# VectorE works on two groups at a time in a graph layer with residual and layer norm

## The chip, the cores and the metric

The kernel runs on one core of a Trainium2 chip. The metric is device time in microseconds (us), the median of three runs. One execution was also taken with the hardware profiler; its records are the trace that this text reads.

A core has five engines with an instruction queue each, which run their queues strictly in order and meet through semaphores: TensorE (PE, with weight loads as PEld), VectorE (DVE), ScalarE (ACT), GpSimd (POOL) and SyncE (SP, which here issues loads and stores). TensorE writes into PSUM, which has eight banks of 2 KB for each of 128 partitions; the other memory is SBUF.

## The reference

There are 100,000 nodes with 128 features (`x`) and 50,000 edges from `src` to `dst`. For every edge the features of one end are projected, and the messages are summed at the other end; the result is added to `x`, and each row is normalised.

```
edge_index = jnp.stack([src, dst])
row, col = (edge_index[0], edge_index[1])
messages = jnp.einsum('ei,oi->eo', x[col], W) + b
out = jax.ops.segment_sum(messages * agg_weight, row, num_segments=x.shape[0])
x = _layernorm(x + out, axis=-1)      # (x - mean) / sqrt(var + 1e-5)
```

## The kernel before

Two stages follow each other. The first (to about 250 us) sorts the edges by node into 411 lists of at most 128 edges each, and is not touched. The second, which the change is about, goes over the nodes in 196 groups of 512 (`GA`; 128 partitions by 4 nodes), and works on several groups at once, each engine in its own written order. For group g:

- POOL gathers the rows of `x` that the lists of the group name, one indirect DMA for each list, into one of 36 places of `xg` (L544). A list starts in one group and can reach into the next. A list waits until the sums of the group eight back of its last one are done (`AHEAD`, L539 to L543).
- VectorE splits the gathered f32 rows into three bf16 parts, so that TensorE can add them exactly (`select`, L982): `rest` is the row less its upper half (L988), `xl` what is left after the next half (L993). Between the two it writes for each list a selection matrix `sel` (L990), a comparison of the edges' nodes with a row of numbers. `lead` says how many groups `select` runs ahead: 4 at first, then up to 6.
- TensorE sums the three parts by selection into bank `AGG` (`aggregate`, L705, products L712, L714, L716); for an odd group it also counts the degrees of the pair (L726).
- ScalarE copies the sums to `aggT` (L1104) and, for an odd group, casts the pair's degrees to `deg` (L1107).
- TensorE projects, two groups behind its sums (`project`, L730): for an even group first the bias by the degrees for both groups of the pair (L739), then four f32 products of `aggT` with the weights (L742), into one of the four `OUT` banks.
- VectorE adds `x` to `OUT` (`add_x`, L999) and takes mean and variance of each row (`moments`, two statistics instructions, L1006).
- ScalarE takes the square root for two groups at once, when the odd one's statistics are there (`spread_of`, L1112), VectorE inverts it and forms the shift (`invert` L1012, `recentre` L1017), and ScalarE normalises the group in four instructions (`normalise`, L1119).
- SP stores the result (L452) and loads the next `x` (L416).

ScalarE's order is `rounds([(keep_sums, 0), (spread_of, 3), (normalise, 5)])` (L1122): in round i it copies the sums of group i, takes the root for groups i-4 and i-3 where i is even, and normalises group i-5. TensorE's is `rounds([(aggregate, 0), (project, 2)])` (L746). VectorE's order is written out in the loop of L1035 to L1043. Neither ScalarE's, TensorE's, POOL's nor SP's order is changed. "Pair p" is used below for the groups 2p and 2p+1.

## Time and profile before

| | before |
|---|---|
| median of 3 runs | 807.73 us (806.84 to 808.74) |
| profiled execution | 807.73 us, span 806.0 us |
| busy share PE, DVE, ACT, POOL | 92%, 92%, 80%, 67% |
| granted TensorE clock, mean | 0.994 |
| DMA packets, bytes | 79478, 139.06 MB |

The span is what the profile's records cover; the rest of the execution's time, 1.7 us, lies around it. The busy share counts only instructions at work, not the waits nor the time in which an engine issues something: POOL's 67% leaves out the time between one gather and the next. In a line of a timeline stand the start, the time taken, the engine, the line of the kernel, the operation and what it writes and reads; "x4" after it says that four instructions of the line follow each other, and the brackets hold the idle time of the engine before it and what ended it.

### The profile page before, as it was taken

The page shows a single profiled execution, that of the slowest core. Times are in us where ns is not written, and L with a number is a line of the kernel's source. Part 1 is how long each engine was busy: PE and PEld are TensorE (multiplying, and loading weights), DVE is VectorE, ACT ScalarE, POOL GpSimd, SP SyncE. Part 2 cuts the span into 40 slices and gives each one's busy share as a digit, 9 for nine tenths or more (in the row PEclk, how much of TensorE's full clock was granted, in tenths as well). Part 3 has the DMA queues.
Part 4 walks back from the last instruction along what each step waited for, and adds up shares of the span by engine and source line. Part 5 has one row for each costly group of instructions (what it writes and reads, how often), then busy time and mean ns, then how long its engine had stood idle before and what let it go on. Part 6 is the DMA issues. An engine that isn't in the chain of part 4 may idle for free.

```text
span 806.0 us, 23159 instructions
## 1 busy us (share of the span) xinstructions
PE 742.2 (92%) x8023; PEld 542.2 (67%) x8025; DVE 743.0 (92%) x2452; ACT 641.0 (80%) x1603; POOL 538.6 (67%) x552
## 2 busy tenths in 40 slices
PE   3889999999999989999899999999999999999995
PEld 3845555555554768777777777777777777777784
DVE  7989898898997799999999999999999999999996
ACT  0157787878781479898898988989989988998998
POOL 3036666666645777777777777777777777777760
PEclk9999999999999999999999999999999999999999
DMA  2001111111131278778778778778878877877884
GB/s 81 2 28 41 29 42 31 39 42 30 54 103 47 78 210 258 240 240 262 229 246 256 241 240 248 235 232 256 251 221 263 250 230 245 249 244 237 249 256 166
DMA packets 79478, 139.06 MB, mean 173 GB/s; under 512 B 18294, under 2 KB 19330, under 8 KB 79362
## 3 DMA queue, kind: packets, MB, share of 16 engines
q1 hardware_dynamic: 62466, 110.49, 41.1%
q0 software_dynamic: 16896, 27.09, 14.6%
q8 instruction: 65, 1.06, 0.5%
q14 instruction: 51, 0.42, 0.2%
HBM read 85.64 MB, written 51.87 MB: 171 GB/s over the span
## 4 chain that ended last, share of the span: by engine, by line
PE 36%; DVE 30%; issue 12%; POOL 10%; ACT 6%; DMA 5%; ACTq 0%; SPq 0%; DVEq 0%; POOLq 0%
PE bank L742 12%; POOL xg L544 10%; DVE oh_s L896 6%; DMA xg<-in_x,table 5%; DVE oh_t L898 4%; DVE stats L1006 4%; PE bank L712 4%; PE bank L716 4%; PE bank L714 4%; DVE sel L990 3%; PE bank L675 3%; DVE rest L988 3%; ACT y L1119 2%; PE bank L726 2%; ACT same_hi L1066 2%
## 5 line engine op out<-in xcount | busy, mean ns | idle before, releaser
L544 POOL DMA_INDIRECT xg<-in_x,table x411 | 409.9, 997 | 135.2 <-issue 103.7
L1119 ACT ACTIVATE y<-h,shift,rstd 128x128 f32<-128x128 f32 x778 | 319.1, 481 | 17.0 <-DVE shift L1017 16.9
L742 PE MATMUL bank<-wT,aggT 128*128 128x128 f32 x1568 | 227.9, 289 | 0.0
L742 PEld LDWEIGHTS bank<-wT,aggT 128*128 128x128 f32 x1568 | 190.6, 192 | 28.8 <-issue 13.8
L714 PE MATMUL bank<-sel,rest 128*128 128x397 bf16 (+52 forms) x720 | 186.5, 261 | 0.0
L712 PE MATMUL bank<-sel,xg 128*128 128x397 bf16 (+52 forms) x720 | 178.8, 262 | 1.9 <-DVE xl L993 1.8
L716 PE MATMUL bank<-sel,xl 128*128 128x397 bf16 (+52 forms) x720 | 177.3, 261 | 0.0
L501 POOL DMA_INDIRECT place_scratch<-word_col,place_row x117 | 121.3, 1037 | 73.5 <-issue 40.5
L1006 DVE BATCH_NORM_STATS2 stats<-h 128x6 f32<-128x256 f32 x392 | 147.8, 417 | 0.2
L999 DVE TENSOR_TENSOR h<-bank,xt 128x512 f32<-128x512 f32 x196 | 133.6, 682 | 7.1 <-PE bank L742 6.5
L1104 ACT COPY aggT<-bank 128x512 f32<-128x512 f32 x196 | 110.5, 564 | 24.0 <-PE bank L716 24.0
L990 DVE TENSOR_SCALAR sel<-iota_win,table 128x397 bf16<-128x397 f16 (+1 forms) x411 | 119.8, 335 | 0.0
L675 PE MATMUL bank<-oh_t,oh_s 128*128 128x411 bf16 x548 | 110.3, 342 | 6.0 <-ACT oh_s L1086 0.8
L988 DVE TENSOR_TENSOR rest<-xg 128x256 f32<-128x256 f32 (+1 forms) x196 | 84.0, 429 | 17.5 <-DMA xg<-in_x,table 16.9
L896 DVE TENSOR_SCALAR oh_s<-iota_nb,slot,word_col 128x128 bf16<-128x128 f16 x274 | 93.7, 342 | 0.1
L1086 ACT ACTIVATE oh_s<-oh_s,ratio_col 128x128 bf16<-128x128 bf16 x274 | 88.6, 393 | 3.0 <-DVE oh_s L896 1.9
L898 DVE TENSOR_SCALAR oh_t<-iota_nb,t_now 128x411 bf16<-128x411 f16 x274 | 90.0, 328 | 0.0
L712 PEld LDWEIGHTS bank<-sel,xg 128*128 128x128 bf16 x720 | 70.9, 98 | 19.5 <-DVE xl L993 2.0
L993 DVE TENSOR_TENSOR xl<-rest 128x256 bf16<-128x256 f32 (+1 forms) x196 | 83.3, 425 | 0.0
L714 PEld LDWEIGHTS bank<-sel,rest 128*128 128x128 bf16 x720 | 70.0, 98 | 18.7 <-issue 0.3
L716 PEld LDWEIGHTS bank<-sel,xl 128*128 128x128 bf16 x720 | 70.0, 97 | 16.7 <-issue 0.3
L675 PEld LDWEIGHTS bank<-oh_t,oh_s 128*128 128x128 bf16 x548 | 48.0, 97 | 48.7 <-DVE oh_s L896 12.3
(155 smaller groups left out, 741.1 us busy)
## 6 DMA issues: line engine op xcount, KB each, us to landing
xt<-in_x SPq DMA_DIRECT2D x195, 256.0 KB
out<-y SPq DMA_DIRECT2D x195, 256.0 KB, 2.6
xg<-in_x,table POOLq DMA_INDIRECT x411
hi_row<-hi_scratch SPq DMA_DIRECT2D x50, 128.0 KB
place_scratch<-word_col,place_row POOLq DMA_INDIRECT x117
place_scratch<-scattered SPq DMA_DIRECT2D x1, 411.0 KB, 3.8
scattered<-place_scratch SPq DMA_DIRECT2D x1, 411.0 KB, 3.0
xt<-in_src SPq DMA_DIRECT2D x1, 192.0 KB
```

Of the source, the lines that this page charges most:

```text
L544: nc.gpsimd.indirect_dma_start(out=xg[:, XG_HOME[k]], out_offset=None, in_=x, in_offset=bass.IndirectOffsetOnAxis(ap=table[:, k, 0:1], axis=0)
L675: last = nc.tensor.matmul(TABLES[w][:, 0:NB], hot, oh_t[:, no % RING], start=(no == 0), stop=False, skip_group_check=True)
L712: nc.tensor.matmul(AGG[q][:, nodes], top[:, xg_at, :, 1], sel[:, at, cols], start=(i == 0), stop=False, skip_group_check=True)
L714: nc.tensor.matmul(AGG[q][:, nodes], middle[:, at, :, 1], sel[:, at, cols], start=False, stop=False, skip_group_check=True)
L716: last = nc.tensor.matmul(AGG[q][:, nodes], xl[:, at], sel[:, at, cols], start=False, stop=(i == len(lists) - 1), skip_group_check=True)
L742: last = nc.tensor.matmul(OUT[u % RO][:, nodes[j]], aggT[:, u % RO, nodes[j]], wT[:], start=False, stop=True, skip_group_check=True)
L896: V.tensor_scalar(oh_s1[:, no % RING], iota_nb[:, 0:P], slot[:, q, i:i + 1], w1_col[:, k * BC + i:k * BC + i + 1], ALU.is_equal, ALU.mult) ...
L898: V.tensor_scalar(oh_t[:, no % RING], iota_nb[:], t_now[:, q, i:i + 1], None, ALU.is_equal).then_inc(s_oh, 1)
L990: V.tensor_scalar(sel[:, XS_HOME[k], 0:WIDTH[k]], iota_win[:, WIN[k]:WIN[k] + WIDTH[k]], table[:, k, 1:2], None, ALU.is_equal).then_inc(s_ ...
L999: V.tensor_tensor(h[:, u].rearrange("p j d -> p (j d)"), OUT[u % RO][:], xt[:, u].rearrange("p j d -> p (j d)"), ALU.add).then_inc(s_h, 1)
L1006: V.bn_stats(stats[:, u, j:j + 2].rearrange("p two f -> p (two f)"), h[:, u, j:j + 2].rearrange("p two d -> p d two")).then_inc(s_stats, 1)
L1119: nc.scalar.activation(y[:, u, j], h[:, u, j], ACT.Identity, bias=shift[:, u, j:j + 1], scale=rstd[:, u, j:j + 1]).then_inc(s_y, 1)
```

## The change

VectorE's second stage goes over 98 pairs of groups instead of 196 groups. One `add_x` adds both groups of a pair, over two PSUM banks that now lie side by side in one tensor (`bank_pair`), once both are projected and both loads of `x` are there. One `select` splits the lists of both groups in one `rest` and one `xl` instruction; the selection matrices stay one for each list. `select` leads by 2 pairs at first and then by 3. `invert` and `recentre` are one step, which now stands right behind the pair's add. The four statistics of a pair stand together behind the split. The places of `xg` and of the split parts are given out by pairs, and the latter are 26 instead of 24. TensorE's sums wait for the split of the pair.

```diff
+    PAIR = [CLASS[g] + CLASS[g + 1] for g in range(0, GA, 2)]
-        for mine in CLASS:
+        for mine in PAIR:
-    XS = 24
+    XS = 26
...
-        bank = [ctx.enter_context(nc.psum_tensor(f"bank{i}", [P, 512], f32)) for i in range(8)]
+        bank_pair = [ctx.enter_context(nc.psum_tensor(f"bank_pair{i}", [P, 2, 512], f32)) for i in range(4)]
+        bank = [bank_pair[i // 2][:, i % 2] for i in range(8)]
+        OUT_PAIR = bank_pair[1::2]
...
-                        need = max(XG_FREED[g], LAST_OF[k] - AHEAD + 1)
+                        need = max(XG_FREED[g // 2], LAST_OF[k] - AHEAD + 1)
-                    pe.wait_ge(s_lower, g + 1)
+                    pe.wait_ge(s_lower, g // 2 + 1)
...
-                def select(g, u, n):
-                    mine = CLASS[g]
+                def select(p):
+                    mine = PAIR[p]
                     into = slice(XS_HOME[mine[0]], XS_HOME[mine[-1]] + 1)
                     rows = slice(XG_HOME[mine[0]], XG_HOME[mine[-1]] + 1)
-                    at_least(dve, s_agg, (XS_FREED[g] + 1) // 2 * 2)
-                    dve.wait_ge(s_land[g % LANDS], 16 * sum(len(CLASS[i]) for i in range(g % LANDS, g + 1, LANDS)))
+                    at_least(dve, s_agg, (XS_FREED[p] + 1) // 2 * 2)
+                    for g in (2 * p, 2 * p + 1):
+                        dve.wait_ge(s_land[g % LANDS], 16 * sum(len(CLASS[i]) for i in range(g % LANDS, g + 1, LANDS)))
                     V.tensor_tensor(rest[:, into], xg[:, rows], top[:, rows, :, 1], ALU.subtract).then_inc(s_upper, 1)
...
-                def add_x(g, u, n):
-                    dve.wait_ge(s_out, g + 1)
-                    dve.wait_ge(s_x[u], 16 * n + 16)
-                    at_least(dve, s_y, 4 * g - 4 * R + 4)
-                    V.tensor_tensor(h[:, u].rearrange("p j d -> p (j d)"), OUT[u % RO][:],
-                                    xt[:, u].rearrange("p j d -> p (j d)"), ALU.add).then_inc(s_h, 1)
+                def add_x(p):
+                    u, n = 2 * p % R, 2 * p // R
+                    dve.wait_ge(s_out, 2 * p + 2)
+                    for both in (u, u + 1):
+                        dve.wait_ge(s_x[both], 16 * n + 16)
+                    at_least(dve, s_y, 4 * (2 * p + 1) - 4 * R + 4)
+                    V.tensor_tensor(h[:, u:u + 2].rearrange("p g j d -> p (g j d)"), OUT_PAIR[p % 2][:].rearrange("p g n -> p (g n)"),
+                                    xt[:, u:u + 2].rearrange("p g j d -> p (g j d)"), ALU.add).then_inc(s_h, 2)
...
-                lead = lambda g: min(6, 4 + g // 4)
-                for g in range(lead(0)):
-                    one(select, g)
-                for g in range(GA + 1):
-                    one(add_x, g)
-                    for ahead in range(g + lead(g), g + 1 + lead(g + 1)):
-                        one(select, ahead)
-                    one(moments, g)
-                    if g == GA - 1:
-                        normalise_rest(g - 2)
-                    one(invert, g - 1)
-                    one(recentre, g - 1)
+                pairs = GA // 2
+                lead = lambda p: min(3, 2 + p // 2)
+                for p in range(lead(0)):
+                    select(p)
+                for p in range(pairs):
+                    add_x(p)
+                    if p:
+                        invert(p - 1)
+                    for ahead in range(p + lead(p), min(p + 1 + lead(p + 1), pairs)):
+                        select(ahead)
+                    for g in (2 * p, 2 * p + 1):
+                        moments(g, g % R, g // R)
+                normalise_rest(GA - 3)
+                invert(pairs - 1)
```

VectorE's queue in the middle of the second stage, before: from an odd group's add (`h`) over the split of a group six further on (`rest`, `sel`, `xl`) and the odd group's statistics to the add of the next even group and its split.

```order
L999 TENSOR_TENSOR h<-bank,xt 128x512
L988 TENSOR_TENSOR rest<-xg 128x256
L990 TENSOR_SCALAR sel<-iota_win,table 128x396
L990 TENSOR_SCALAR sel<-iota_win,table 128x397
L993 TENSOR_TENSOR xl<-rest 128x256
L1006 BN_STATS stats<-h 128x6 x2
L999 TENSOR_TENSOR h<-bank,xt 128x512
L988 TENSOR_TENSOR rest<-xg 128x384
```

The same place in VectorE's queue now: one add for the pair, the reciprocal and shift of the pair before, the split of a pair three further on, all four statistics, and the next pair's add.

```order
L1005 TENSOR_TENSOR h<-bank_pair,xt 128x1024
L1018 RECIPROCAL rstd<-std 128x8
L1020 SCALAR_TENSOR_TENSOR shift<-stats,rstd 128x8
L992 TENSOR_TENSOR rest<-xg 128x512
L994 TENSOR_SCALAR sel<-iota_win,table 128x397
L994 TENSOR_SCALAR sel<-iota_win,table 128x396
L994 TENSOR_SCALAR sel<-iota_win,table 128x397
L994 TENSOR_SCALAR sel<-iota_win,table 128x396
L997 TENSOR_TENSOR xl<-rest 128x512
L1012 BN_STATS stats<-h 128x6 x4
L1005 TENSOR_TENSOR h<-bank_pair,xt 128x1024
```

Between the add that ends a pair and that pair's last statistics stood the split of one group; now the split of two, the reciprocal and shift, and the first group's statistics stand there.

The end of VectorE's queue before: the last two adds, with the reciprocal and shift of the pair before between them, the last statistics, and VectorE's share of the last normalisations (`y`).

```order
L999 TENSOR_TENSOR h<-bank,xt 128x512
L1006 BN_STATS stats<-h 128x6 x2
L1012 RECIPROCAL rstd<-std 128x8
L1017 SCALAR_TENSOR_TENSOR shift<-stats,rstd 128x8
L999 TENSOR_TENSOR h<-bank,xt 128x512
L1006 BN_STATS stats<-h 128x6 x2
L1025 TENSOR_SCALAR y<-h,rstd,shift 128x128 x2
L1012 RECIPROCAL rstd<-std 128x8
L1017 SCALAR_TENSOR_TENSOR shift<-stats,rstd 128x8
L1025 TENSOR_SCALAR y<-h,rstd,shift 128x128 x4
```

The end of VectorE's queue now, from the last pair's add on.

```order
L1005 TENSOR_TENSOR h<-bank_pair,xt 128x1024
L1018 RECIPROCAL rstd<-std 128x8
L1020 SCALAR_TENSOR_TENSOR shift<-stats,rstd 128x8
L1012 BN_STATS stats<-h 128x6 x4
L1028 TENSOR_SCALAR y<-h,rstd,shift 128x128 x2
L1018 RECIPROCAL rstd<-std 128x8
L1020 SCALAR_TENSOR_TENSOR shift<-stats,rstd 128x8
L1028 TENSOR_SCALAR y<-h,rstd,shift 128x128 x4
```

Behind the last add there are now four statistics and one reciprocal with its shift more than the two statistics that stood there before.

## Rows read from the trace of the kernel before

**Rows 1.** The page: span and busy time by engine.

```profile
span 806.0 us, 23159 instructions
...
PE 742.2 (92%) x8023; PEld 542.2 (67%) x8025; DVE 743.0 (92%) x2452; ACT 641.0 (80%) x1603; POOL 538.6 (67%) x552
```

**Rows 2.** Groups by line, POOL: busy us, mean ns | idle before, its releasers.

```profile
L544 POOL DMA_INDIRECT xg<-in_x,table x411 | 409.9, 997 | 135.2 <-issue 103.7 <-PE bank L716 21.3 <-DVE table L917 10.1
```

**Rows 3.** Line 544 on POOL: ns min/median/max, first and last start.

```profile
L544 POOL DMA_INDIRECT xg<-in_x,table x411: 947/952/1402, 247.7 to 781.8; - x137
```

**Rows 4.** Waits of POOL, 270 to 806 us: total, times, longest.

```profile
POOL xg L544 <- PE bank L716: 21.3, 70, 0.3
```

**Rows 5.** VectorE's timeline over two groups, 544 to 562 us.

```profile
547.18 0.19 DVE L1012 RECIPROCAL rstd<-std 128x8 f32<-128x8 f32 x1
...
547.51 0.69 DVE L999 TENSOR_TENSOR h<-bank,xt 128x512 f32<-128x512 f32 x1
548.12 0.41 DVE L988 TENSOR_TENSOR rest<-xg 128x256 f32<-128x256 f32 x1
548.46 0.55 DVE L990 TENSOR_SCALAR sel<-iota_win,table 128x397 bf16<-128x397 f16 x2
548.92 0.42 DVE L993 TENSOR_TENSOR xl<-rest 128x256 bf16<-128x256 f32 x1
549.25 0.76 DVE L1006 BATCH_NORM_STATS2 stats<-h 128x6 f32<-128x256 f32 x2
...
555.66 0.55 DVE L988 TENSOR_TENSOR rest<-xg 128x384 f32<-128x384 f32 x1
```

**Rows 6.** Timeline of all engines, 444 to 450 us.

```profile
444.29 0.75 DVE L1006 BATCH_NORM_STATS2 stats<-h 128x6 f32<-128x256 f32 x2
...
444.96 0.67 DVE L999 TENSOR_TENSOR h<-bank,xt 128x512 f32<-128x512 f32 x1
445.07 0.30 ACT L1112 ACTIVATE std<-stats,eps 128x8 f32<-128x8 f32 x1 [0.32 <-DVE stats L1006]
...
447.29 0.57 ACT L1107 CAST deg<-bank 64x512 bf16<-64x512 f32 x1
...
447.96 0.40 PE L739 MATMUL bank<-b,deg 32*128 32x128 bf16 x8 [0.94 <-ACT aggT L1104]
```

**Rows 7.** The same, 448 to 455 us: the odd group's projection.

```profile
450.94 1.16 PE L742 MATMUL bank<-wT,aggT 128*128 128x128 f32 x8
```

**Rows 8.** TensorE's timeline, 544 to 562 us: two odd projections.

```profile
545.64 1.16 PE L742 MATMUL bank<-wT,aggT 128*128 128x128 f32 x8
...
550.81 1.16 PE L742 MATMUL bank<-wT,aggT 128*128 128x128 f32 x8
```

**Rows 9.** TensorE's timeline: degree products behind gaps.

```profile
301.66 0.40 PE L739 MATMUL bank<-b,deg 32*128 32x128 bf16 x8 [1.81 <-ACT aggT L1104]
...
651.33 0.40 PE L739 MATMUL bank<-b,deg 32*128 32x128 bf16 x8 [1.58 <-ACT aggT L1104]
...
739.05 0.40 PE L739 MATMUL bank<-b,deg 32*128 32x128 bf16 x8 [1.80 <-ACT aggT L1104]
```

**Rows 10.** Stretches behind gaps: PE, PEld, DVE, ACT, POOL, clock, DMA, GB/s.

```profile
651.30:655.90 4.60, 4.57 (x37) 3.31 (x38) 4.60 (x14) 4.27 (x12) 3.61 (x4) 0.64 0.86 253
739.00:744.00 5.00, 4.95 (x53) 4.15 (x54) 4.97 (x16) 4.68 (x12) 3.98 (x4) 1.00 0.84 251
```

**Rows 11.** VectorE's timeline: the start, behind the clock's fall, the end.

```profile
261.14 0.43 DVE L988 TENSOR_TENSOR rest<-xg 128x256 f32<-128x256 f32 x1 [1.23 <-DMA xg<-in_x,table]
...
287.73 0.69 DVE L999 TENSOR_TENSOR h<-bank,xt 128x512 f32<-128x512 f32 x1
...
657.06 0.69 DVE L999 TENSOR_TENSOR h<-bank,xt 128x512 f32<-128x512 f32 x1 [0.63 <-PE bank L742]
...
799.40 0.69 DVE L999 TENSOR_TENSOR h<-bank,xt 128x512 f32<-128x512 f32 x1
```

More of the change, by code:

```diff
@@ L991, in select @@
                                         table[:, k, 1:2], None, ALU.is_equal).then_inc(s_sel, 1)
-                    dve.wait_ge(s_upper, g + 1)
+                    dve.wait_ge(s_upper, p + 1)
                     V.tensor_tensor(xl[:, into], rest[:, into], middle[:, into, :, 1], ALU.subtract).then_inc(s_lower, 1)
-                def add_x(g, u, n):
-                    dve.wait_ge(s_out, g + 1)
-                    dve.wait_ge(s_x[u], 16 * n + 16)
-                    at_least(dve, s_y, 4 * g - 4 * R + 4)
-                    V.tensor_tensor(h[:, u].rearrange("p j d -> p (j d)"), OUT[u % RO][:],
-                                    xt[:, u].rearrange("p j d -> p (j d)"), ALU.add).then_inc(s_h, 1)
+                def add_x(p):
[6 more added lines that the diff above has]
+                                    xt[:, u:u + 2].rearrange("p g j d -> p (g j d)"), ALU.add).then_inc(s_h, 2)
                 def moments(g, u, n):
@@ L1007, in moments, with invert @@
                                    h[:, u, j:j + 2].rearrange("p two d -> p d two")).then_inc(s_stats, 1)
-                def invert(g, u, n):
-                    if u % 2:
-                        dve.wait_ge(s_std, g // 2 + 1)
-                        V.reciprocal(rstd[:, u - 1:u + 1], std[:, u - 1:u + 1]).then_inc(s_rstd, 1)
-                def recentre(g, u, n):
-                    if u % 2:
-                        dve.wait_ge(s_rstd, g // 2 * 2 + 1)
-                        V.scalar_tensor_tensor(shift[:, u - 1:u + 1], stats[:, u - 1:u + 1, :, 1], -1.0, rstd[:, u - 1:u + 1],
-                                               ALU.mult, ALU.mult).then_inc(s_rstd, 1)
+                def invert(p):
+                    u = 2 * p % R
+                    dve.wait_ge(s_std, p + 1)
+                    V.reciprocal(rstd[:, u:u + 2], std[:, u:u + 2]).then_inc(s_rstd, 1)
+                    dve.wait_ge(s_rstd, 2 * p + 1)
+                    V.scalar_tensor_tensor(shift[:, u:u + 2], stats[:, u:u + 2, :, 1], -1.0, rstd[:, u:u + 2],
+                                           ALU.mult, ALU.mult).then_inc(s_rstd, 1)
                 def normalise_rest(g):
@@ L1026, in normalise_rest @@
                                         ).then_inc(s_y_dve, 1)
-                def one(stage, g):
-                    if 0 <= g < GA:
-                        stage(g, g % R, g // R)
-                lead = lambda g: min(6, 4 + g // 4)
-                for g in range(lead(0)):
-                    one(select, g)
-                for g in range(GA + 1):
-                    one(add_x, g)
-                    for ahead in range(g + lead(g), g + 1 + lead(g + 1)):
-                        one(select, ahead)
-                    one(moments, g)
-                    if g == GA - 1:
-                        normalise_rest(g - 2)
-                    one(invert, g - 1)
-                    one(recentre, g - 1)
+                pairs = GA // 2
[12 more added lines that the diff above has]
+                invert(pairs - 1)
                 for g in range(GA - 2, GA):
```

## The prediction

> **What bounds the kernel now.** I read four views, in this order: the busy shares, POOL's gathers and their waits, the timelines of VectorE, ScalarE and TensorE over a few groups, and the clock by stretches.
>
> The shares [rows 1] show VectorE and TensorE both at 92% of the span, which names two bounds and so none. POOL's gathers decide. The first starts at 247.7 and the last of 411 at 781.8, with a mean of 997 ns and 135.2 us idle before them in all, of which 10.1 stand before the first: 125 / 410 = 0.30 us each [rows 2, 3]. The longest wait of any gather for TensorE is 0.3 us, no longer than that gap [rows 4]. POOL thus runs without a pause from 247.7 to about 783, 23 us before the end, at 1.30 us a gather. With 411 lists in 98 pairs of groups (79 pairs with four, 19 with five, by the kernel's tables) that is 4.19 x 1.30 = 5.45 us a pair. Check: the add of group 7 starts at 287.73 and that of group 195 at 799.40 [rows 11], which is 511.67 / 94 = 5.44 us a pair.
>
> The others are hardly faster. TensorE, undisturbed, needs 5.17 us from one odd projection to the next [rows 8]. VectorE's instructions follow each other without a gap for long stretches [rows 5]. So nothing may become 0.3 us a pair slower without setting the time.
>
> Beside the engines there is a loop between them, and its slack is what the change touches. ScalarE works in a fixed order: the copy of an even group's sums, the square root for the odd group's statistics three groups back, four normalisations, the next copy, the degree cast, four normalisations. The root waits for VectorE, and all behind it waits too. [rows 6] show it once with nothing else in the way: the odd group's statistics end at 445.04 (444.29 + 0.75), the root starts at 445.07, four normalisations and the copy follow, the cast stands at 447.29, and TensorE, idle for 0.94 us, gets the degrees at 447.96. It then projects the even group, sums the next odd one with its degrees, and projects that: the last product starts at 450.94 and ends at 452.10 [rows 7]. From the end of the statistics to the end of the projection that VectorE's add waits for: 452.10 - 445.04 = 7.06 us. This projection is of the group four further on (two pairs). Before the change VectorE needs, from the odd group's add to the end of its statistics, the add 0.61, a split 0.34 + 0.46 + 0.33 = 1.13 and two statistics 0.75 [rows 5, 6], together 2.5. The loop is 2.5 + 7.06 + 0.03 = 9.6 us for two pairs, 4.8 a pair: below POOL's 5.45, so it costs nothing.
>
> **The change part by part.** Fixed prices first. A split over 256 numbers occupies VectorE for 0.34 us, one over 384 lasts 0.14 longer [rows 5]. So 128 numbers cost 0.135 us, 256 cost 0.27, and about 0.07 an instruction is fixed. Merging two adds, two splits of each kind into one removes three instructions a pair: 3 x 0.07 = 0.2 us of VectorE. POOL hides that: VectorE would then only wait longer for gathers.
>
> The merged instructions have no row. An add over 1024 numbers and two banks lies between 0.61 (one half alone) and 1.22 (two halves); I take 0.61 + 4 x 0.135 = 1.15, nearest to the upper row. The split over 512 is 0.34 + 0.27 = 0.61, its second step 0.33 + 0.27 = 0.60. Four selections are 4 x 0.23 = 0.92. So a split of a pair with four lists is 2.13, with five 0.74 + 1.15 + 0.74 = 2.63, and 2.23 on the mean.
>
> The order counts for more. A pair now runs: add, reciprocal and shift of the pair before (0.33 from 547.18 to 547.51 [rows 5]), the whole split of a later pair, then all four statistics (0.67 + 0.75 = 1.42). The odd group's statistics, for which ScalarE waits, end at 1.15 + 0.33 + 2.23 + 1.42 = 5.13 us behind the start of the add, and no longer at 2.5. ScalarE's and TensorE's order is not changed, so the rest of the loop is the same 7.06. The loop is 5.13 + 7.06 + 0.03 = 12.22 us for two pairs, **6.11 us a pair**. That is above POOL (5.45), TensorE (5.17) and VectorE (5.05, as the next instruction starts 0.08 ahead of the last statistics' end), and it becomes the bound. What waits: VectorE about 1.0 us a pair at its add, for the second projection, and behind the add stand the shift, the split and the statistics, so TensorE and ScalarE wait for them in turn; ScalarE for the statistics, TensorE 6.11 - 5.17 = 0.9 us a pair for the degree cast. POOL will stop at times at its limit of eight groups ahead; at 5.45 of 6.11 us it has room. A split now waits for both groups' gathers: eight groups are 24 us at the new pace, of which some 12 lie between a split and its sums, so 12 are left, in which POOL issues nine gathers.
>
> The other edits cost nothing. The places for selections grow from 24 to 26, and by the tables the gathers' limits are the same for all 411 lists. The wait for two loads instead of one is covered: the loads are issued eight groups ahead. The reciprocal now comes right behind the add, and its root is ready 0.35 us behind the statistics, under the add's 1.15.
>
> Start: the first pairs need both groups' gathers. Pair 1 can be split from 261.14 [rows 11] on, until 263.4; TensorE's pair (5.17 and the last product's tail, 5.3) puts the first add at 268.7. It is followed by a split with five lists and four statistics (5.2); the split ends at 272.5, and the second add stands at 277.8. Behind it stand two splits, so its statistics end at 285.0. The third add is at 286.8, the fourth (pair 3, groups 6 and 7) at 285.0 + 7.09 = 292.1. In the kernel before, group 7 was added at 287.73: 4.4 us are lost there.
>
> Sum: 94 pairs x 6.11 = 574.3; the last turn of the loop has no split left (-2.2). Last add at 292.1 + 574.3 - 2.2 = 864.2. Behind the last add there were 806.0 - 799.4 = 6.6 us; the pair's statistics end 2.9 instead of 1.4 us behind it, so 8.1. Span 872.3. The profiled execution took 807.73 for a span of 806.0 [rows 1], and the median shown is that same 807.73; with these 1.7 us: 874.0.
>
> TensorE's clock adds a little. Between 300 and 780 us there are eight gaps of 1.4 us or more ahead of the degree products, the first before 301.66 and the last before 739.05 [rows 9]; behind one, the 1.58 us before 651.33, the granted clock fell from its upper level, 2.4 GHz, towards the lower, 1.2 GHz (a mean of 0.64 over the stretch), behind the other seven, of up to 1.82 us, it did not (for the last see [rows 10]). After the fall VectorE's add came at 657.06 [rows 11], where the 452.10 - 447.96 = 4.14 us of [rows 6, 7] would have it at 651.33 + 4.14 + 0.03 = 655.50: 1.56 us. From the start above (gaps between adds of 5.3 and some 6.9) every second pair would have a gap of about 1.6: 47 of them, one in eight with a fall, 6 x 1.56 = 9 us, of which half reaches the end, since two such loops run interleaved: 5 us. **Forecast: 879 us.**
>
> **Rivals.** *The clock falls at every long gap.* Then each turn of the loop is 1.56 longer: 13.8 for two pairs, 6.9 a pair, 94 x 0.78 = 73 more: 948 us. For it: the fall at 651. Against it: seven gaps of the same size without one. The Trainium skill, "TensorE: Matmul & The Clock Gate", section "A second HAM failure mode: psum-queue depth-cycling", says that short idles between groups of matmuls, if frequent, make the clock swing to and fro; by it this rival would be the likely one. Seven of eight gaps here speak against it.
>
> *Not slower.* The place is ScalarE's root. If the loop closes in less than 2 x 5.44 = 10.9 us, 1.3 below my sum, POOL keeps setting the pace. Then the price is the gathers' alone: 809 us (the tail's 1.5 longer) at 997 ns each; with less VectorE work beside them the gathers may come down to their shortest, 0.947 [rows 3], 411 x 0.05 = 20 less, 789 us. For it: VectorE is 92% busy and gets 0.2 us a pair back, ScalarE's wait for its root is now only 0.32 us and TensorE has such a gap only at times [rows 6, 9]. Against it: each step of the 7.06 stands in one row of an order that isn't changed.
> The Trainium skill, "VectorE: DVE Perf Modes", section on the TRN2 errata, says that a fixed latency is paid per instruction and that few large tiles are better than many small; the rows' 0.07 us agrees, and by that alone the sum would be 98 x 0.2 = 20 us less than before, 788.
>
> **How the numbers follow.** Forecast 0.80, clock at every gap 0.07, not slower 0.13 (0.09 faster, 0.04 the same). For the likeliest case the loop's part on VectorE lies between 4.6 (the add at its lower bound) and 5.3 and the rest between 6.9 and 7.2, 11.5 to 12.5 for two pairs, 5.75 to 6.25 a pair: 94 x 0.36 = 34 less to 94 x 0.14 = 13 more, and with no fall at all or some thirty 840 to 910 us. The range leaves out the two rivals, with 0.20 together, and goes a little beyond these ends, 832 to 912. A difference under 0.2% (1.6 us) can't be told from none here. Faster 0.09, same 0.04, slower 0.87.
>
> **What would show it.** In the changed profile: VectorE waiting for L742's product ahead of nearly every add, about 1 us each; ScalarE's root waiting for the statistics by over 1 us a pair; TensorE waiting about 0.9 us a pair for ScalarE at the degree products; adds 6.1 us apart on the mean; POOL with waits on TensorE's sums longer than 0.3; three instructions less a pair, the add near 1.2 us. Wrong would be: POOL still without a pause, or adds 5.4 us apart.

## The result: 930 us, slower by 15%

The changed kernel took 930.27 us, the median of 12 runs (922.83 to 946.16); the kernel before, run beside it, 806.64 (803.29 to 808.74). The ratio is 1.151, with an interval from 1.148 to 1.155 (disturbed executions are left out of the ratio, so it is not quite the quotient of the medians). The forecast was 879 us and the range ended at 912: direction right, size wrong by 51 us. The profiled execution took 928.07 us for a span of 926.3. First its page: the span, the busy time by engine and TensorE's granted clock in 40 slices (tenths of full speed).

```profile
span 926.3 us, 22777 instructions
PE 780.9 (84%) x8023; PEld 566.2 (61%) x8025; DVE 733.9 (79%) x2158; ACT 641.6 (69%) x1603; POOL 567.0 (61%) x552
...
PEclk9979999999999888898999999999998999898798
```

Every share is lower than in [rows 1], although VectorE and ScalarE have about the same work: they wait. TensorE's busy time rose by 39 us with the same 8023 products, POOL's by 28 with the same gathers. In nine of the 40 slices the clock stands at 8, in two at 7.

Next the waits from 300 to 900 us: who waits for whom, us in total, times, longest us.

```profile
DVE h L1005 <- issue: 126.7, 62, 5.0
...
ACT std L1113 <- DVE stats L1012: 99.8, 87, 2.1
PE bank_pair L742 <- ACT aggT L1105: 90.1, 54, 2.7
POOL xg L547 <- PE bank_pair L719: 87.3, 65, 3.4
```

This is the ring that the prediction named: VectorE's add (the row calls the reason "issue", but it starts 0.1 us behind the projection), ScalarE's root for the statistics, TensorE for the degrees. POOL, which no wait for TensorE held for more than 0.3 us before [rows 4], now waits up to 3.4 us for sums. It is no longer what sets the pace.

One turn of the ring, undisturbed, in the timeline from 500 to 516 us (start, duration, engine, line; the idle time before it in brackets):

```profile
502.44 1.41 DVE L1012 BATCH_NORM_STATS2 stats<-h 128x6 f32<-128x256 f32 x4
...
503.89 0.30 ACT L1113 ACTIVATE std<-stats,eps 128x8 f32<-128x8 f32 x1 [1.30 <-DVE stats L1012]
...
504.89 1.23 DVE L1005 TENSOR_TENSOR h<-bank_pair,xt 128x1024 f32<-128x1024 f32 x1 [1.04 <-issue]
...
506.11 0.58 ACT L1108 CAST deg<-bank_pair 64x512 bf16<-64x512 f32 x1
...
506.79 0.40 PE L742 MATMUL bank_pair<-b,deg 32*128 32x128 bf16 x8 [0.90 <-ACT aggT L1105]
...
509.79 1.16 PE L745 MATMUL bank_pair<-wT,aggT 128*128 128x128 f32 x8
...
511.04 1.23 DVE L1005 TENSOR_TENSOR h<-bank_pair,xt 128x1024 f32<-128x1024 f32 x1 [0.92 <-issue]
```

The statistics end at 503.85, the root follows 0.04 later, the cast and the degree products follow, the odd projection ends at 509.79 + 1.16 = 510.95, and the add starts at 511.04. From the end of the statistics to the end of the projection: 7.10 us (forecast 7.06, from [rows 6, 7]). From the add at 504.89 to this one: 511.04 - 504.89 = 6.15 us (forecast 6.11).

But not every turn is like that. The same rows between 376 and 398 us:

```profile
379.39 1.20 DVE L1005 TENSOR_TENSOR h<-bank_pair,xt 128x1024 f32<-128x1024 f32 x1
...
382.39 0.42 PE L742 MATMUL bank_pair<-b,deg 32*128 32x128 bf16 x8 [2.14 <-ACT aggT L1105]
382.75 2.08 PE L745 MATMUL bank_pair<-wT,aggT 128*128 128x128 f32 x8
...
386.92 1.16 PE L745 MATMUL bank_pair<-wT,aggT 128*128 128x128 f32 x8
...
388.17 1.23 DVE L1005 TENSOR_TENSOR h<-bank_pair,xt 128x1024 f32<-128x1024 f32 x1 [3.27 <-issue]
...
393.35 1.23 DVE L1005 TENSOR_TENSOR h<-bank_pair,xt 128x1024 f32<-128x1024 f32 x1
```

And the clock just behind the gap, and over two longer stretches (the columns are those of [rows 10]; the third from the end is the granted clock):

```profile
382.00:386.00 4.00, 3.61 (x22) 2.96 (x23) 2.90 (x9) 3.38 (x10) 3.04 (x3) 0.58 0.78 217
320.00:380.00 60.00, 52.19 (x473) 39.76 (x472) 45.27 (x117) 41.83 (x103) 37.71 (x36) 0.89 0.60 186
500.00:560.00 60.00, 50.24 (x519) 39.75 (x520) 51.24 (x130) 46.17 (x116) 43.07 (x40) 1.00 0.67 211
```

TensorE was idle for 2.14 us, and the first eight products of the projection then last 2.08 us instead of 1.16: the clock is at 0.58 of full speed, close to the lower of its two levels (1.2 of 2.4 GHz). From the degree products to the end of the odd projection it takes 386.92 + 1.16 - 382.39 = 5.69 us, where [rows 6, 7] have 4.14. Two pairs take 393.35 - 379.39 = 13.96 us here, mostly 12.3 to 12.4 where the clock stays up, and 12.9 with a split of five lists. From 500 to 560 us it stays up, and VectorE is busy for 51 us of 60; from 320 to 380 us it stands at 0.89 on the mean, and VectorE does 45 us of work. Between 296 and 916 us I count 23 such falls; behind 21 of them the add comes about 1.6 us late, behind two (311 and 874 us) 3.0.

### The profile page after: what moved, and what is told of

Read it like the earlier page. It is cut to its first block and busy times, and to the rows that moved or that the text cites. A ratio compares the mean times of both kernels' runs of the same rounds, so it can differ in the third digit from the quotient of the medians.

```text
span 926.3 us, 22777 instructions
## 1 busy us (share of the span) xinstructions
PE 780.9 (84%) x8023; PEld 566.2 (61%) x8025; DVE 733.9 (79%) x2158; ACT 641.6 (69%) x1603; POOL 567.0 (61%) x552
## 3 DMA queue, kind: packets, MB, share of 16 engines
q8 instruction: 65, 1.06, 0.5%
## 5 line engine op out<-in xcount | busy, mean ns | idle before, releaser
L547 POOL DMA_INDIRECT xg<-in_x,table x411 | 438.5, 1067 | 214.2 <-issue 114.0
L745 PE MATMUL bank_pair<-wT,aggT 128*128 128x128 f32 x1568 | 242.7, 301 | 0.0
L1005 DVE TENSOR_TENSOR h<-bank_pair,xt 128x1024 f32<-128x1024 f32 x98 | 119.8, 1222 | 148.5 <-issue 148.0
L745 PEld LDWEIGHTS bank_pair<-wT,aggT 128*128 128x128 f32 x1568 | 203.3, 203 | 31.0 <-issue 13.0
L715 PE MATMUL bank_pair<-sel,xg 128*128 128x397 bf16 (+52 forms) x720 | 189.0, 275 | 9.5 <-DVE xl L997 9.5
L717 PE MATMUL bank_pair<-sel,rest 128*128 128x397 bf16 (+52 forms) x720 | 196.0, 274 | 0.0
L719 PE MATMUL bank_pair<-sel,xl 128*128 128x397 bf16 (+52 forms) x720 | 186.4, 273 | 0.0
L1105 ACT COPY aggT<-bank_pair 128x512 f32<-128x512 f32 x196 | 111.2, 567 | 33.9 <-PE bank_pair L719 33.7
L678 PE MATMUL bank_pair<-oh_t,oh_s 128*128 128x411 bf16 x548 | 110.2, 342 | 6.0 <-ACT oh_s L1087 0.8
L715 PEld LDWEIGHTS bank_pair<-sel,xg 128*128 128x128 bf16 x720 | 74.6, 104 | 30.0 <-DVE xl L997 10.2
L717 PEld LDWEIGHTS bank_pair<-sel,rest 128*128 128x128 bf16 x720 | 73.6, 103 | 22.7 <-issue 2.5
```

What stands on the lines that cost most here:

```text
L547: nc.gpsimd.indirect_dma_start(out=xg[:, XG_HOME[k]], out_offset=None, in_=x, in_offset=bass.IndirectOffsetOnAxis(ap=table[:, k, 0:1], axis=0)
L678: last = nc.tensor.matmul(TABLES[w][:, 0:NB], hot, oh_t[:, no % RING], start=(no == 0), stop=False, skip_group_check=True)
L715: nc.tensor.matmul(AGG[q][:, nodes], top[:, xg_at, :, 1], sel[:, at, cols], start=(i == 0), stop=False, skip_group_check=True)
L717: nc.tensor.matmul(AGG[q][:, nodes], middle[:, at, :, 1], sel[:, at, cols], start=False, stop=False, skip_group_check=True)
L719: last = nc.tensor.matmul(AGG[q][:, nodes], xl[:, at], sel[:, at, cols], start=False, stop=(i == len(lists) - 1), skip_group_check=True)
L745: last = nc.tensor.matmul(OUT[u % RO][:, nodes[j]], aggT[:, u % RO, nodes[j]], wT[:], start=False, stop=True, skip_group_check=True)
```

## The experiments

Three questions: is the ring what costs the time, and through which part of the new order (theory A: the statistics behind the split); do the clock's falls make up what the forecast missed (theory C); and what is left over when the ring is opened. "Before" is the kernel before, run on the same chip.

### Putting the statistics ahead of the split

```
 add_x(p)
 if p:
     invert(p - 1)
-for ahead in range(p + lead(p), ...):
-    select(ahead)
 for g in (2 * p, 2 * p + 1):
     moments(g, g % R, g // R)
+for ahead in range(p + lead(p), ...):
+    select(ahead)
```

> The kernel after, with VectorE's four statistics ahead of the split instead of behind it (add, reciprocal and shift, statistics, split). Theory A (the loop over the statistics): from the add's start to the statistics' end VectorE now needs 1.15 + 0.33 + 1.42 = 2.9 us, the loop is 2.9 + 7.1 = 10.0 us for two pairs, 5.0 a pair, under POOL's pace. Then POOL sets it again: 411 gathers from 247.7 on and some 25 us behind the last: 808 to 815 us if a gather takes the 997 ns of before, about 836 if it keeps the 1067 ns of the kernel after. Theory B (the wide instructions and the wait for whole pairs cost the time, wherever the statistics stand): over 880 us. Waits of ScalarE's root for the statistics: A well under 1 us a pair, B over 1.

Measured: 826.02 us, 1.026 of before (1.024 to 1.027), between theory A's two times, as the gathers are between its two lengths. Moving two lines takes back 104 us, with every merged instruction still there. POOL is the bound again, with a slightly longer gather than in [rows 2] (groups by line; then POOL's wait from 300 to 800 us, as [rows 4]):

```profile
L547 POOL DMA_INDIRECT xg<-in_x,table x411 | 419.7, 1021 | 141.4 <-issue 119.3 <-PE bank_pair L719 12.0 <-DVE table L920 10.1
```

```profile
POOL xg L547 <- PE bank_pair L719: 4.3, 14, 0.3
```

No wait above 0.3 us, as before the change. So theory A holds: the merging alone doesn't let the ring set the pace, the place of the statistics does.

### Putting the shift behind the statistics as well

```
 add_x(p)
+for g in (2 * p, 2 * p + 1):
+    moments(g, g % R, g // R)
 if p:
     invert(p - 1)
 for ahead in ...:
     select(ahead)
-for g in (2 * p, 2 * p + 1):
-    moments(g, g % R, g // R)
```

> The kernel after, with the order add, statistics, reciprocal and shift, split. Theory A: add to the end of the statistics 1.15 + 1.42 = 2.6 us, loop 9.7 us for two pairs, 0.3 shorter than with the reciprocal ahead of the statistics; as POOL sets the pace in both, the same time as that one within 0.5%, 808 to 836 us. If the loop still had a hand in it there, this one is faster. Theory B: over 880 us.

Measured: 882.15 us, 1.095 (1.093 to 1.097): expected too low by at least 46 us. The statistics are earlier still and yet the kernel is slower. VectorE's and ScalarE's timeline, 500 to 514 us:

```profile
508.20 1.22 DVE L1005 TENSOR_TENSOR h<-bank_pair,xt 128x1024 f32<-128x1024 f32 x1
...
510.80 0.18 DVE L1018 RECIPROCAL rstd<-std 128x8 f32<-128x8 f32 x1
...
511.02 0.17 DVE L1020 SCALAR_TENSOR_TENSOR shift<-stats,rstd 128x8 f32<-128x8 f32 x1
...
511.22 1.65 ACT L1120 ACTIVATE y<-h,shift,rstd 128x128 f32<-128x128 f32 x4 [1.17 <-DVE shift L1020]
...
513.24 0.31 ACT L1113 ACTIVATE std<-stats,eps 128x8 f32<-128x8 f32 x1
```

Nobody waits at the root now. ScalarE waits 1.17 us for the shift, ahead of the four normalisations that stand before the root in its order. There is a second ring: add to shift's end 3.0 us, four normalisations 1.55, copy 0.47, root 0.21, four normalisations 1.54, copy 0.47, cast 0.57, 0.07, TensorE 4.14, 0.03: 12.05 us for two pairs. Measured here, from the add at 502.22 to that at 514.39: 12.17. In the changed kernel this ring has the shift right behind the add and is slack; I had not looked for it.

To test that reading, the same kernel with ScalarE's normalisations two groups later, which takes them out of that ring:

```
-rounds([(keep_sums, 0), (spread_of, 3), (normalise, 5)])
+rounds([(keep_sums, 0), (spread_of, 3), (normalise, 7)])
```

> The kernel with the split last (882 us), but ScalarE normalises each group two rounds later, so that it doesn't want the shift at once. Theory G (a second loop, over the shift: add 1.15, statistics 1.42, shift 0.4, normalisations and copies 4.2, degree cast 0.6, TensorE 4.2 are 12 us for two pairs, 6.0 a pair): the wait of ScalarE's normalisations for the shift goes, POOL sets the pace, 824 to 834 us. Rival H (the late split keeps TensorE waiting for sums): 870 us or more.

Measured: 836.89 us, 1.037 (1.033 to 1.041), 45 less, 3 above the upper end expected. POOL sets the pace with gathers of 1056 ns on the mean; in the first experiment they took 1021. ScalarE's wait for the shift is gone from the table of waits; its wait for the statistics, which stands there now, is short (300 to 800 us):

```profile
ACT std L1113 <- DVE stats L1012: 57.0, 89, 0.8
```

And the opposite, the changed kernel with its shift moved behind the statistics, as late as it can stand, while the statistics come 0.33 us sooner:

```
 add_x(p)
-if p:
-    invert(p - 1)
 for ahead in ...: select(ahead)
 for g in (2 * p, 2 * p + 1): moments(g, ...)
+if p:
+    invert(p - 1)
```

> The kernel after, with reciprocal and shift of the pair before moved behind the four statistics (add, split, statistics, reciprocal and shift). Theory G (the second loop, over the shift): the statistics come 0.33 us sooner, but the shift stands at 1.15 + 2.23 + 1.42 + 0.33 = 5.1 us instead of 1.5 behind the add's start, with the 9.05 us behind it 14.2 us for two pairs, 7.1 a pair: 970 us without falls of the clock, up to 1100 with one at each gap. If only the loop over the statistics counts: 0.17 us a pair less than the kernel after, 890 to 925 us.

Measured: 1105.9 us, 1.368 (1.365 to 1.371), 6 above the upper end. One turn, from its timeline:

```profile
665.24 1.22 DVE L1005 TENSOR_TENSOR h<-bank_pair,xt 128x1024 f32<-128x1024 f32 x1 [6.92 <-PE bank_pair L745]
...
670.27 1.65 ACT L1120 ACTIVATE y<-h,shift,rstd 128x128 f32<-128x128 f32 x4 [5.95 <-DVE shift L1020]
...
675.19 0.61 PE L742 MATMUL bank_pair<-b,deg 32*128 32x128 bf16 x8 [1.44 <-ACT aggT L1105]
...
682.24 1.23 DVE L1005 TENSOR_TENSOR h<-bank_pair,xt 128x1024 f32<-128x1024 f32 x1 [6.45 <-PE bank_pair L745]
```

ScalarE stands still for 5.95 us until the shift comes, 5.03 us behind the add; TensorE then starts 4.92 later, with a fallen clock, and takes 7.05 us to the add instead of 4.17: 17.0 us for two pairs. So the shift's ring is shown from both sides, taken away in the last run and made longer here.

### Keeping TensorE busy in the gap

Four products of 512 columns, into rows of the degree bank that nobody reads, ahead of TensorE's wait for the degrees:

```
 if u % 2 == 0:
+    for _ in range(4 if 4 <= g else 0):
+        nc.tensor.matmul(DEG[(g // 2 + 1) % 2][64:96], ones_deg[:], age_col[...], ...)
     pe.wait_ge(s_degc, g // 2 + 1)
```

> The kernel after, with four products of 512 columns into unused rows of a degree bank ahead of TensorE's wait for the degrees; they use some 0.85 us of the time in which it idles there, and their result is read by nobody. Theory C (each fall of the clock costs its full 1.58 us, 23 of them, since the next step can't make it up): no or few falls, 926 - 36 = about 890 us, pairs 6.2 us apart on the mean. Rival D (the falls are a sign of the waits and cost little): 920 to 930 us. If the falls stay, mean clock under 0.95, nothing is decided.

Measured: 892.99 us, 1.108 (1.106 to 1.110), so theory C. The clock by slices and three adds in a row:

```profile
PEclk9999999999997999999999999999999999999998
```

```profile
499.04 1.22 DVE L1008 TENSOR_TENSOR h<-bank_pair,xt 128x1024 f32<-128x1024 f32 x1 [1.02 <-issue]
...
505.17 1.23 DVE L1008 TENSOR_TENSOR h<-bank_pair,xt 128x1024 f32<-128x1024 f32 x1 [0.90 <-issue]
...
511.33 1.23 DVE L1008 TENSOR_TENSOR h<-bank_pair,xt 128x1024 f32<-128x1024 f32 x1 [0.42 <-issue]
```

Steps of 6.13 and 6.16 us here, no slice below 9 from 290 us to the last, and 930.27 - 892.99 = 37.3 us less. By 23 falls that is 1.62 us each, close to what one costs in the timeline (13.96 - 12.37 = 1.59). From the fourth add to the last it takes 585.2 us (298.62 to 883.84); in the changed kernel that is 622.8. TensorE does more work than before and the kernel is faster.

### Which of the merged steps lengthens the ring

The changed kernel with one add for each group, all else merged (the narrow kernel that its expectation names is the run behind it):

```
-dve.wait_ge(s_out, 2 * p + 2)
-V.tensor_tensor(h[:, u:u + 2]..., OUT_PAIR[p % 2]..., xt[:, u:u + 2]..., ALU.add).then_inc(s_h, 2)
+for g in (2 * p, 2 * p + 1):
+    dve.wait_ge(s_out, g + 1)
+    V.tensor_tensor(h[:, u]..., OUT[u % RO]..., xt[:, u]..., ALU.add).then_inc(s_h, 1)
```

> The kernel after, with only the add taken apart again: one for the even group as soon as it is projected, one for the odd group behind it. Theory A, with what the narrow kernel in the new order showed (860 us): the even group's add then lies ahead of the wait and out of the loop, 12.3 - 0.54 = 11.8 us for two pairs, 5.9 a pair, gaps on TensorE short enough that the clock seldom falls: 855 to 870 us. Rival (the wide splits, which are left, make the rest of the loss): 900 us or more.

Measured: 859.96 us, 1.064 (1.062 to 1.067). Its timeline, 500 to 514 us, without the split:

```profile
501.12 0.69 DVE L1005 TENSOR_TENSOR h<-bank_pair,xt 128x512 f32<-128x512 f32 x1 [0.58 <-PE bank_pair L745]
...
504.41 1.41 DVE L1012 BATCH_NORM_STATS2 stats<-h 128x6 f32<-128x256 f32 x4
505.74 0.67 DVE L1005 TENSOR_TENSOR h<-bank_pair,xt 128x512 f32<-128x512 f32 x1
507.04 0.69 DVE L1005 TENSOR_TENSOR h<-bank_pair,xt 128x512 f32<-128x512 f32 x1 [0.63 <-PE bank_pair L745]
...
512.93 0.69 DVE L1005 TENSOR_TENSOR h<-bank_pair,xt 128x512 f32<-128x512 f32 x1 [0.59 <-PE bank_pair L745]
```

The even group's add, 0.6 us, now lies ahead of the wait, and two pairs take 512.93 - 501.12 = 11.81 us instead of 12.37. From the fourth pair's last add to that of the last pair it takes 555.5 us (294.76 to 850.26). With the filler products it took 585.2, in the changed kernel 622.8. So of the 67 us between the two kernels in that stretch about 30 are the shorter ring, and 37 go with the clock (0.986 on the mean instead of 0.941).

The other way round, the narrow instructions of before in the changed order:

```
 for p in range(pairs):
+    both(add_x, p)
+    if p:
+        both(invert, p - 1)
+        both(recentre, p - 1)
+    for ahead in ...:
+        both(select, ahead)
+    both(moments, p)
```

> The kernel before, with its narrow instructions (two adds, two splits for a pair) and its waits by single groups, in the order of the kernel after: both adds of a pair, reciprocal and shift of the pair before, both splits of the pair three further on, all four statistics. Theory A (the loop over the statistics): the adds 2 x 0.61, 0.33, the splits 2.36, the statistics 1.42 are 5.33 us, the loop 12.4 us for two pairs, 6.2 a pair without falls of the clock, and with falls about 6.6 on the mean as in the kernel after: 900 to 945 us. Theory B (the wide instructions cost the time): within 3% of the kernel before, 800 to 830 us.

Measured: 859.89 us, 1.066 (1.062 to 1.070), between what the two theories gave. The adds of VectorE's timeline from 548 us:

```profile
548.65 0.67 DVE L999 TENSOR_TENSOR h<-bank,xt 128x512 f32<-128x512 f32 x1
...
550.46 0.69 DVE L999 TENSOR_TENSOR h<-bank,xt 128x512 f32<-128x512 f32 x1 [1.14 <-PE bank L742]
...
562.67 0.69 DVE L999 TENSOR_TENSOR h<-bank,xt 128x512 f32<-128x512 f32 x1 [1.40 <-PE bank L742]
```

The odd add waits, the even one does not, and two pairs take 12.2 us here, 12.0 on the mean. Narrow or merged splits make no difference in this order (859.89 and 859.96). With narrow instructions the order costs 53 us; in this order the merged add, with the falls it brings, costs the other 70. Not so in the other order: with the statistics first, the kernel with the merged add is at 826. The expectation of this run had left out that a narrow even add is done before the wait begins.

### What is left: the gathers

With the ring open, 826 us are still 20 above before. POOL runs without a pause from 300 us on, so each gather must last longer: 1021 ns against 997 in [rows 2] is 411 x 0.024 = 10 us of it. Its only long pauses, 4.88 and 1.94 us before the gathers at 289.56 and 293.70, when it waits for the first sums, are some 6 more; together they account for the last gather's start, at 797.2 instead of 781.8. Is it the width of the splits? The first experiment's kernel with a split for each group:

```
-    V.tensor_tensor(rest[:, into], ...)          # once for both groups
+    for g in (2 * p, 2 * p + 1):
+        V.tensor_tensor(rest[:, into], ...)      # once a group, and so xl
```

> The kernel with the statistics ahead of the split (826 us), but each pair's split again as two of one group each; the add stays one for the pair. Theory E (gathers that start during a wide split last longer, and POOL sets the pace there): the mean gather falls back to about 1.00 us, the last one starts at 247.6 + 410 x 1.30 = 781, span about 806, time 805 to 812 us. Rival F (waiting for whole pairs, not the width, costs the 20 us): 820 to 830 us, gathers as before in their mean of 1.03.

Measured: 821.47 us, 1.018 (1.015 to 1.022): not faster than 812, and the gathers no shorter. Rival F's two numbers are met, but its reason is not seen: a split here no longer waits for a pair's gathers, and yet the last gather starts at 797.9, 16 us later than in [rows 3], of which 411 x 0.034 = 14 are the gathers' own length. And the kernel before with only the split merged, everything else as it was:

> The kernel before, with only the split done for two groups at once (behind the even group's add); adds, statistics and shifts stay where they were, group by group. Theory E (gathers stretched by wide splits): mean gather 1.03 to 1.04 us, POOL without a pause, last gather at about 797, 818 to 826 us. Rival F2 (the width of the split costs nothing, POOL's gathers stay at 1.00): 804 to 810 us. If the order alone made the loss, this one has none of it beyond the gathers' stretch.

Measured: 813.51 us, 1.010 (1.006 to 1.014). The gathers' group of the two, narrow first:

```profile
L547 POOL DMA_INDIRECT xg<-in_x,table x411 | 423.9, 1031 | 137.3 <-issue 106.5 <-PE bank_pair L719 20.7 <-DVE table L920 10.1
```

```profile
L545 POOL DMA_INDIRECT xg<-in_x,table x411 | 407.9, 992 | 137.9 <-issue 98.7 <-PE bank L717 29.1 <-DVE table L918 10.1
```

1031 ns with narrow splits, 992 with wide ones: theory E missed both times, so the width alone doesn't stretch the gathers. For the second run rival F2 had the gathers right and the time 3.5 us too low. (What this run lost lies at the end: its last gather starts 1.2 us later than in [rows 3], at 783.0, but its last split 2.9 later and its last add at 805.62, 6.2 behind the one in [rows 11].)

What remained is *when* a gather starts. In the changed kernel, 400 to 700 us, I compared each gather's start with what VectorE was doing: those that start inside an add or the statistics last 0.95 us on the mean, inside a selection 1.03, inside a step of a split 1.30 (72 of 196; where two rows overlap, the later one counts). Before: 0.95, 1.06 and 1.05. POOL's and VectorE's rows of the changed kernel from 500 us:

```profile
500.10 0.69 DVE L992 TENSOR_TENSOR rest<-xg 128x512 f32<-128x512 f32 x1
...
500.39 1.22 POOL L547 DMA_INDIRECT xg<-in_x,table  x1 [0.44 <-issue]
...
500.71 1.21 DVE L994 TENSOR_SCALAR sel<-iota_win,table 128x397 bf16<-128x397 f16 x4
...
501.84 0.68 DVE L997 TENSOR_TENSOR xl<-rest 128x512 bf16<-128x512 f32 x1
...
501.92 1.43 POOL L547 DMA_INDIRECT xg<-in_x,table  x1 [0.30 <-issue]
...
504.01 0.95 POOL L547 DMA_INDIRECT xg<-in_x,table  x1 [0.67 <-issue]
...
505.27 0.95 POOL L547 DMA_INDIRECT xg<-in_x,table  x1 [0.30 <-issue]
```

The first two start inside a split and last 1.22 and 1.43; the next two, beside statistics and the add, 0.95.

These rows say more. The first gather ends at 501.61, 0.82 us behind the end of the split step in which it started (500.79); the second at 503.35, 0.83 behind its step (502.52). So it is throughout. Between 300 and 800 us 116 gathers of the changed kernel last over 1.0 us, and each of them ends 0.81 to 0.84 us behind the end of a split step (98) or of a selection (18). The same holds for all 96 in the kernel before, and for the 115, 106 and 94 with the statistics first, with narrow splits as well, and with the wide split alone. A gather thus waits until the VectorE instruction is done, and loses what is left of it. That is how splits of one width give two means. In the changed kernel 58 gathers start well inside a step (0.10 us or more behind its start, 0.15 or more ahead of its end), with 0.42 us of it left on the mean; with the wide split alone it is 59, with 0.23 us left. Where in the step a gather falls counts, and not the width alone.

If so, statistics laid between the steps of the split should leave a gather more often free. The kernel before, with narrow instructions, one of the two statistics behind the split's first step and the other ahead of its second:

```
 V.tensor_tensor(rest[:, into], xg[:, rows], top[...], ALU.subtract)
+between(0)
 for k in mine:
     V.tensor_scalar(sel[...], ...)
+between(2)
 V.tensor_tensor(xl[:, into], rest[:, into], middle[...], ALU.subtract)
```

> The kernel before, group by group, with a group's two statistics put between the steps of the split: add, first split step, statistics, selections, statistics, second split step. In the traces a gather that starts during an add or a statistics instruction takes 0.95 us, one that starts during a split or a selection 1.04 to 1.09 on the mean. Theory E2 (a gather is held up by unbroken stretches of split and selection): breaking them up brings the mean gather from 1.00 to 0.97 or less, 411 x 0.03 = 12 us or more, as far as VectorE (5.3 us a pair) lets it: 792 to 802 us. Rival (the holds depend on which instruction a gather meets, not on the length of the stretch): mean 0.99 to 1.01, 803 to 810 us. The loop over the statistics gets 0.3 us shorter and was not the bound, so it changes nothing.

Measured: 803.82 us against 807.44, 0.995 (0.993 to 0.997). Its gathers:

```profile
L544 POOL DMA_INDIRECT xg<-in_x,table x411 | 404.7, 985 | 134.9 <-issue 106.1 <-PE bank L716 18.9 <-DVE table L917 10.0
```

985 ns, 12 less than in [rows 2]: 411 x 0.012 = 4.9 us, of which 3.6 were measured. The time lies in the rival's range, at its lower end, and the mean 5 ns below the rival's: the direction is as theory E2 has it, the size is not. Between 300 and 800 us 68 gathers are held over 1.0 us, instead of 96. This is the only version here that beats the kernel before, by half a per cent.

## Why the prediction missed

**The bound and its change: right.** POOL set the pace before, the ring over the statistics does after. The two pieces came out at 5.23 us on VectorE (498.62 to 503.85; forecast 5.13 on the mean and 5.03 for this pair's four lists) and 7.10 behind it (forecast 7.06). The 0.2 us are the four selections: 501.84 - 500.71 = 1.13 instead of 0.92. On the mean two pairs without a fall take 12.44 us (460 to 645 us), forecast 12.22. The sum over rows in which nothing else waited nearly held, and the single move of the statistics shows where the cost is.

**Start and tail: nearly right.** The first four adds were forecast at 268.7, 277.8, 286.8 and 292.1 and came at 268.58, 279.46, 290.35 and 295.52: 3.4 us late, 1.7 and 1.9 of it at two places where TensorE had waited 4.0 us for a split; behind them the granted clock was 0.69 to 0.77 and 0.81 (272.4 to 279, and 285 to 290.3).

```profile
272.49 0.24 PE L715 MATMUL bank_pair<-sel,xg 128*128 128x153 bf16 x1 [4.00 <-DVE xl L997]
...
283.38 0.22 PE L715 MATMUL bank_pair<-sel,xg 128*128 128x107 bf16 x1 [4.02 <-DVE xl L997]
...
918.28 1.23 DVE L1005 TENSOR_TENSOR h<-bank_pair,xt 128x1024 f32<-128x1024 f32 x1 [1.01 <-issue]
```

The last add starts at 918.28, and the end comes 926.3 - 918.28 = 8.0 us later (forecast 8.1).

**The clock: the step that failed.** From the fourth add to the last it took 622.8 us, not the 574.3 - 2.2 = 572.1 of the sum: 50.7 more, where the prediction put 5 for the clock. It took seven of eight gaps without a fall in the kernel before as the rate for the kernel after: six falls, and "half reaches the end". There were 23, and all of it reached the end: 23 x 1.59 = 37 us, which is what the filler gave back (622.8 - 585.2 = 37.6 in this stretch). Of the other 13, 47 x (12.44 - 12.22) = 10 us is the ring being a little longer than the sum; some 3 us are not assigned.

Two things were wrong in it. First the gaps: I took 1.6 us for every second pair. In the changed trace 11 gaps of 1.36 to 1.7 us ahead of the degree products brought one fall, 30 of 1.8 us or more brought 22. The rate before was read from gaps no longer than 1.82 us [rows 9], so it said nothing of longer ones. A gap's length alone doesn't decide: before, four gaps of 1.80 to 1.82 us brought no fall and one of 1.58 did, and in the kernel with two adds three of five gaps of 1.60 to 1.73 us did. Second, the feedback. A fall delays one add by 1.6 us. The pair behind it then finds its projection done and follows at VectorE's minimum (388.17 to 393.35, 5.18 us), and the odd and the even pairs' turns of the ring, which share VectorE, bunch together: TensorE's next gap was 1.8 us or longer again (to 2.7) behind 22 of the 23 falls. The steps become 8.8 and 5.2 instead of 6.2 and 6.2, and this goes on until about 450 us and returns after 660. Behind the fall at 437 us and one more long gap, the steps went back to 6.1 and 6.3 by 498 us and the gaps to 1.7 or less. That one fall brings the next is read from this sequence; no run tested it by itself, and six of the eight long gaps without a fall were followed by another long one too. What the rows do show is that nothing of a fall was absorbed by the other pair's turn, since its add stands right behind on VectorE: the "half" fails for that reason.

**The rivals.** "The clock falls at every long gap" gave 948 us with a price of 1.56 a turn. The price was right and the count was half of the turns; the truth lay between that rival and the forecast, and 0.07 was too little for it. The Trainium skill, "TensorE: Matmul & The Clock Gate", section "A second HAM failure mode: psum-queue depth-cycling", tells of a kernel in which frequent short idles make the clock swing. The trace after agrees for gaps of 1.8 us and more (22 of 30); I had set that rule aside on eight gaps, half of them under 1.7 us. "Not slower" fell with the first trace; what speaks for its mechanism is that the order with statistics first does put POOL back at the head. Its price, gathers that get shorter with less VectorE work, went the wrong way: 1067 ns in the changed kernel, 1021 in the first experiment, as the splits held more of them: 116 of 317 lasted over 1.0 us in the changed kernel, 96 of 370 before (300 to 800 us).

**The range.** Its 910 was worked out with the ring at 6.25 us a pair and some thirty falls at half price: 874 + 13 + 23. At full price the same case is 874 + 13 + 47 = 934, and 930 would have lain inside. One unproved "half" made the range too narrow.

## What to carry to other kernels

Before merging or reordering on one engine, write down each ring that runs over several engines (here add, statistics, root, cast, products, add; and add, shift, normalisations, cast, products, add) and compare its length with the pace of the bound: here an instruction's place in the ring cost more than its fixed price saved. Put what another engine waits for ahead of what nobody waits for; here two lines in the other order were worth 104 us. Where the ring makes TensorE idle, count a clock's fall in full, and ask whether the delay makes the next gap longer; a few products that fill the gap are a cheap test.

## What the runs showed of the hardware

- The clock's falls came in chains here. In the changed kernel gaps of 1.36 to 1.7 us brought 1 fall in 11, gaps of 1.8 us or more 22 in 30; 21 of the 23 falls cost 1.6 us and two 3.0, and a turn of the kernel with the shift behind the statistics lost 2.9 (7.05 instead of 4.17). Four filler products a pair made the kernel 37 us faster.
- An add over 1024 numbers and two neighbouring banks takes 1.22 to 1.23 us from start to end, two over 512 follow each other in 0.61 + 0.69: about 0.07 us saved, as the rows before had it.
- A gather on POOL takes 0.95 us beside adds and statistics. Each gather over 1.0 us, between 300 and 800 us in the five traces counted above, ended 0.81 to 0.84 us behind the end of a split step or of a selection: by these rows it is held until that instruction is done. The Trainium skill, "SBUF — State Buffer", section "SBUF: two separate sides", says that VectorE and GpSimd share a port pair, and that whichever holds it shuts the other out for a whole instruction; VectorE takes it for an instruction in a two-port mode, and against a GpSimd instruction that reads SBUF also for one with two inputs from SBUF. The traces agree: a split step reads two inputs from SBUF and holds a gather, an add with one input in PSUM and the statistics with one input do not (0.95 us). That it is this port pair which holds them is not shown: no run tested it by itself. What decides where in a step the gathers fall, and with it their mean in each kernel (992 to 1067 ns), stays open.
